# A causal self-attention stage reordered on all engines, in a decoder kernel of two layers

**Profile.** One profiled execution on the slowest core, in us unless ns is written; L12 is line 12 of the kernel. 1 busy time (PEld: TensorE's weight loads), 2 busy tenths in 40 slices (PEclk: granted clock), 3 DMA queues, 4 the chain that ended last, 5 costly groups with the idle time before them and its releaser, 6 DMA issues.

```text
span 375.1 us, 6433 instructions; the slowest of 8 cores (364.0 to 375.1 us)
## 1 busy us (share of the span) xinstructions
PE 322.8 (86%) x1794; PEld 222.6 (59%) x1794; DVE 221.2 (59%) x537; ACT 129.5 (35%) x312; POOL 96.0 (26%) x112
## 2 busy tenths in 40 slices
PE   2998998898899988887877998897769989999992
PEld 1554324233233665566666866784439879999981
DVE  2754233432324175846676785244337999999994
ACT  0320232222224202432267421040106646666660
POOL 2740011110123303000243000006005545555520
PEclk9997569655658678969899998999999999999997
DMA  7995000000000000000000006001204456655200
GB/s 182 312 297 198 0 2 1 2 1 0 2 0 3 0 0 1 2 0 3 0 0 3 0 1 198 0 0 40 87 0 125 136 146 172 176 165 180 90 16 29
DMA packets 13826, 24.09 MB, mean 64 GB/s; under 512 B 2072, under 2 KB 8032, under 8 KB 13408
## 3 DMA queue, kind: packets, MB, share of 16 engines
q1 hardware_dynamic: 13792, 23.68, 21.0%
HBM read 23.41 MB, written 0.26 MB: 63 GB/s over the span
## 4 chain that ended last, share of the span: by engine, by line
PE 67%; DVE 15%; issue 9%; ACT 4%; DMA 2%; POOL 1%; DVEq 1%; POOLq 0%; SPq 0%; ACTq 0%
PE bank L446 9%; PE bank L328 6%; PE bank L404 6%; PE bank L744 6%; PE bank L745 5%; PE bank L746 5%; PE bank L455 4%; PE bank L598 3%; PE bank L333 3%; PE bank L412 2%; PE bank L383 2%; PE bank L418 2%; PE bank L678 2%; DMA W<-in_weights 2%; DVE stats L1063 1%
## 5 line engine op out<-in xcount | busy, mean ns | idle before, releaser
L1164 DVE TENSOR_REDUCE nm<-bank 128x1 f32<-128x128 f32 (+3 forms) x64 | 28.5, 487 | 50.9 <-PE bank L412 50.9
L1046 POOL TENSOR_TENSOR w13l<-fbuf,w13h 128x512 fp32r<-128x512 f32 x36 | 46.8, 1302 | 40.1 <-ACT w13h L910 38.7
L404 PE MATMUL bank<-r_a 32*128 32x128 f32 (+3 forms) x128 | 45.5, 677 | 0.1
L446 PE MATMUL bank<-r_a 32*128 32x512 f32 (+3 forms) x128 | 41.1, 703 | 4.3 <-DVE r_a L1170 3.0
L744 PE MATMUL bank<-XTh,w13h 128*128 128x256 f32 x144 | 40.9, 284 | 1.8 <-DVE XTl L1459 1.8
L745 PE MATMUL bank<-XTh,w13l 128*128 128x256 f32 x144 | 40.8, 283 | 0.0
L746 PE MATMUL bank<-XTl,w13h 128*128 128x256 f32 x144 | 40.7, 283 | 0.0
L810 ACT ACTIVATE r_b<-bank 128x512 f32<-128x512 f32 (+1 forms) x32 | 14.6, 489 | 47.3 <-PE bank L446 47.1
L1513 DVE TENSOR_TENSOR w2l<-fbuf,w2h 128x256 fp32r<-128x256 f32 x36 | 29.0, 807 | 1.1 <-ACT w2h L916 0.3
L744 PEld LDWEIGHTS bank<-XTh,w13h 128*128 128x128 f32 x144 | 27.6, 192 | 2.0 <-issue 2.0
L746 PEld LDWEIGHTS bank<-XTl,w13h 128*128 128x128 f32 x144 | 27.6, 192 | 0.0
(11 more groups left out here) (216 smaller groups left out, 642.0 us busy)
## 6 DMA issues: line engine op xcount, KB each, us to landing
fbuf<-in_experts SPq DMA_DIRECT2D x36, 256.0 KB, 3.1
fbuf<-in_experts SPq DMA_DIRECT2D x36, 128.0 KB, 2.6
fbuf<-in_f SPq DMA_DIRECT2D x1, 2304.0 KB
W<-in_weights SPq DMA_DIRECT2D x1, 1544.0 KB, 21.0
W<-in_weights SPq DMA_DIRECT2D x1, 1280.0 KB, 10.9
W<-in_weights SPq DMA_DIRECT2D x1, 776.0 KB, 12.9
BR<-in_rows SPq DMA_DIRECT2D x1, 516.0 KB, 16.0
XT<-in_xt SPq DMA_DIRECT2D x2, 256.0 KB, 5.1
```

The source lines that it names most:

```text
L404: mm(bank[n % RING][:, 0:P * (g + 1)], Q2[t][heads(i), g * P:(g + 1) * P], K2[t][heads(i), 0:P * (g + 1)], start=True, stop=True)
L446: mm(bank[4 + m % RING][:, 0:S - P * kb_], K2[t][heads(i), P * kb_:P * (kb_ + 1)], Q2[t][heads(i), P * kb_:S], start=True, stop=True).then ...
L1046: pool.tensor_tensor(w13l[:, c % N13], raw13[:, c % NR], w13h[:, c % N13].bitcast(F32), ALU.subtract)\
L1164: V.tensor_reduce(nm[t % 2][:, at_:at_ + 1], bank[n % RING][:, 0:cols], AX.X, ALU.max)\
```

**Starting point.**

- time, median of 3 runs (lowest to highest): 376.73 us (375.84 to 376.92)
- the profiled execution's own time: 376.67 us
- its span on the slowest core, core 1: 375.1 us
- spans of the 8 cores: 364.0 to 375.1 us
- TensorE busy, core 1: 322.8 us (86%)
- VectorE / ScalarE / GpSimd busy, core 1: 221.2 / 129.5 / 96.0 us
- chain that ended last, by engine: PE 67%; DVE 15%; issue 9%; ACT 4%; DMA 2%

**Computes.**

```python
x = inputs @ W_qkv + b_qkv
x = x.reshape(Bv, HEADS, Sv, -1)
q, k, v = jnp.split(x, 3, axis=-1)
scale = (2 * HIDDEN) ** (-0.5)
qk = jnp.einsum('bhse,bhte->bhst', q, k) * scale
mask = jnp.triu(jnp.full((Sv, Sv), -jnp.inf, dtype=qk.dtype), k=1)
attn = jax.nn.softmax(qk + mask, axis=-1)
sa = jnp.einsum('bhst,bhte->bhse', attn, v).reshape(Bv, Sv, -1)
return sa @ W_out + b_out
...
x = _layernorm(x + _L0_attn_ref(x, L0_attn_W_qkv, L0_attn_b_qkv, L0_attn_W_out, L0_attn_b_out), axis=-1)
```

**Change tried.** In a step of the main loop, the work between two steps moves between its two pairs of heads: after the first pair's products TensorE does `weighted`, `turn_maxima` and `turn_sums`, then `fill`, then the second pair. VectorE empties bank 7 (`attended_in`) ahead of the first pair's maxima, the rest of `attended` after them, and `put_maxima` stands ahead of the second pair's maxima. In the opening, the projections of tiles 2 and 3 and the turns of the values are spread over the score groups 0 to 3 of tile 0; the fills of groups 1 to 3 are left out and three stand ahead of `turn_maxima(0)`. The last tile gets a fill ahead of every second shifted product. Biases and the first part of the constants are loaded ahead of the key and value weights, and ScalarE does a one-column exponent first. The strings ORDER are changed too, for all four engines.

```diff
@@ -46,6 +46,8 @@
 RING = 3
 LEAD = NJ + 1
 SCORE_ORDER = (2, 3, 0, 1)
+Q_BANK = (0, 1, 3, 3)
+FILLERS = 1
...
     "pe": (
-          "0111011111111111111110110001001110001001101000011100011001101011110100010010011000100101100101010100"
-          "11101111110100001011111"),
...
@@ -290,9 +295,10 @@
                         .then_inc(group[h]["xt_in"], 16)
                     if h == 0:
                         load_weights("a_q", "a_kv", "w_aq")
+                        sp.dma_start(BC[:, :], cols).then_inc(s["w_bc"], 16)
+                        sp.dma_start(K[:, 0:K_FIRST], consts[:, 0:K_FIRST]).then_inc(s["w_c"], 16)
                         load_weights("a_kv", "x0_k", "w_akv")
-                        sp.dma_start(BC[:, :], cols).then_inc(s["w_bc"], 16)
-                        sp.dma_start(K[:, :], consts).then_inc(s["w_c"], 16)
+                sp.dma_start(K[:, K_FIRST:], consts[:, K_FIRST:]).then_inc(s["w_c2"], 16)
...
@@ -366,17 +372,23 @@
                 def heads(i):
                     return slice(HT * i, HT * i + HT)
 
-                def project(t):
+                def project_queries(t):
                     h, u = divmod(t, HN)
                     if u == 0:
                         pe.wait_ge(group[h]["xt_in"], 16)
                     if t == 0:
                         pe.wait_ge(s["w_aq"], 16)
-                    pe.wait_ge(s["a_pad"], t + 1)
+                    if t < 3:
+                        pe.wait_ge(s["a_pad"], t + 1)
+                    else:
+                        pe.wait_ge(s["a_qr"], 3)
                     for k in range(KC):
-                        last = mm(bank[t][:, :].rearrange("p (c e) -> p c e", e=2 * DH)[:, :, 0:DH],
+                        last = mm(bank[Q_BANK[t]][:, :].rearrange("p (c e) -> p c e", e=2 * DH)[:, :, 0:DH],
                                   XT[h][:, k, u * P:(u + 1) * P], w("a_q")[:, k, :], start=(k == 0), stop=(k == KC - 1))
                     last.then_inc(s["a_tq"], 1)
+
+                def project_keys(t):
+                    h, u = divmod(t, HN)
                     if t == 0:
                         pe.wait_ge(s["w_akv"], 16)
                     for k in range(KC):
@@ -399,7 +411,7 @@
                     n = HPT * group_ + SCORE_ORDER.index(i)
                     if n >= RING:
                         pe.wait_ge(s["a_mx"], n - RING + 1)
-                    else:
+                    elif n < 2:
                         pe.wait_ge(s["a_qr"], n + 1)
                     mm(bank[n % RING][:, 0:P * (g + 1)], Q2[t][heads(i), g * P:(g + 1) * P],
                        K2[t][heads(i), 0:P * (g + 1)], start=True, stop=True)
@@ -415,17 +427,18 @@
                 def fill(n):
                     if n < HPT * GROUPS:
                         pe.wait_ge(s["a_mx"], n - RING + 1)
-                        mm(bank[n % RING][:, :], identb[:], causalb[:].unsqueeze(1).to_broadcast([P, 4, P]),
-                           start=True, stop=True)
+                        for _ in range(FILLERS):
+                            mm(bank[n % RING][:, :], identb[:], causalb[:].unsqueeze(1).to_broadcast([P, 4, P]),
+                               start=True, stop=True)
 
                 def scores(group_):
-                    for pair in (SCORE_ORDER[0:2], SCORE_ORDER[2:4]):
-                        for i in pair:
+                    for j in (0, 2):
+                        for i in SCORE_ORDER[j:j + 2]:
                             score(group_, i)
-                        for i in pair:
+                        for i in SCORE_ORDER[j:j + 2]:
                             hide_later(group_, i)
-                        if group_ >= 1:
-                            fill(HPT * group_ + (4 if i == SCORE_ORDER[3] else 2))
+                        if group_ == NJ:
+                            fill(HPT * group_ + j + 2)
 
                 def turn_maxima(t):
                     pe.wait_ge(s["a_mx"], HPT * NJ * (t + 1))
@@ -435,7 +448,7 @@
                         pe.wait_ge(s["a_sat"], t - 1)
                     tr(bank[3][:, 0:P], nm[t % 2][:], ident).then_inc(s["a_nt"], 1)
 
-                def shifted(t, kb_, i):
+                def shifted(t, kb_, i, fill_first=False):
                     m = HPT * (NJ * t + kb_) + i
                     if kb_ == 0 and i == 0:
                         pe.wait_ge(s["a_qm"], t + 1)
@@ -443,6 +456,9 @@
                         pe.wait_ge(s["a_ex"], m - RING + 1)
                     elif m == 0:
                         pe.wait_ge(s["a_v"], NT)
+                    if fill_first:
+                        mm(bank[4 + m % RING][:, :], identb[:], causalb[:].unsqueeze(1).to_broadcast([P, 4, P]),
+                           start=True, stop=True)
                     mm(bank[4 + m % RING][:, 0:S - P * kb_], K2[t][heads(i), P * kb_:P * (kb_ + 1)],
                        Q2[t][heads(i), P * kb_:S], start=True, stop=True).then_inc(s["a_st"], 1)
 
@@ -473,9 +489,10 @@
                     for kb_ in range(NJ):
                         for i in range(HPT):
                             yield
-                            shifted(t, kb_, i)
-                        yield
-                        weighted(NJ * t + kb_ - 1)
+                            shifted(t, kb_, i, fill_first=i % 2 == 0)
+                            if i == 1:
+                                yield
+                                weighted(NJ * t + kb_ - 1)
                         if kb_ == 2:
                             yield
                             turn_sums(t - 1)
@@ -632,32 +649,44 @@
                     last.then_inc(g["d_v"], 1)
 
 
-                for t in range(3):
-                    project(t)
-                project(3)
+                for t in range(2):
+                    project_queries(t)
+                    project_keys(t)
                 values(0)
-                for n in range(NJ):
-                    scores(n)
-                    if n + 1 < NT:
-                        values(n + 1)
+                scores(0)
+                project_queries(2)
+                scores(1)
+                project_keys(2)
+                values(1)
+                scores(2)
+                project_queries(3)
+                project_keys(3)
+                scores(3)
+                values(2)
+                for n in range(HPT * NJ, HPT * NJ + 3):
+                    fill(n)
                 turn_maxima(0)
-                scores(NJ)
+                scores(4)
+                values(3)
                 for n in range(GROUPS - NJ):
                     t, kb_ = divmod(n, NJ)
-                    for i in range(HPT):
-                        shifted(t, kb_, i)
-                        if n + LEAD < GROUPS:
-                            score(n + LEAD, SCORE_ORDER[i])
-                            if i % 2:
-                                hide_later(n + LEAD, SCORE_ORDER[i - 1])
-                                hide_later(n + LEAD, SCORE_ORDER[i])
-                                fill(HPT * (n + LEAD) + i + 1)
-                    if n:
-                        weighted(n - 1)
-                    if kb_ == NJ - 1:
-                        turn_maxima(t + 1)
-                    if kb_ == 2 and t:
-                        turn_sums(t - 1)
+                    ahead = n + LEAD
+                    for j in (0, 2):
+                        for i in (j, j + 1):
+                            shifted(t, kb_, i)
+                            if ahead < GROUPS:
+                                score(ahead, SCORE_ORDER[i])
+                        if ahead < GROUPS:
+                            for i in (j, j + 1):
+                                hide_later(ahead, SCORE_ORDER[i])
+                        if j == 0:
+                            if n:
+                                weighted(n - 1)
+                            if kb_ == NJ - 1:
+                                turn_maxima(t + 1)
+                            if kb_ == 2 and t:
+                                turn_sums(t - 1)
+                        fill(HPT * ahead + j + 2)
                 interleave("pe", half)
 
                 def keep_warm(n, spare=bank[3]):
@@ -883,17 +912,21 @@
                         A(qT[h][:, blk, :], m_[0][:, blk * HALF:(blk + 1) * HALF], ACT.Identity,
                           bias=col("d_q")[:, blk:blk + 1], scale=1.0 / D).then_inc(g["d_q"], 1)
 
-                for t in range(3):
+                act.wait_ge(s["a_pad"], 5)
+                A(first[:], nm[0][:, 0:1], ACT.Exp)
+                act.wait_ge(s["w_c"], 16)
+                key_side(0)
+                key_side(1)
+                value_side(0)
+                for t in range(2, NT):
                     key_side(t)
-                value_side(0)
-                key_side(3)
-                for t in range(1, NT):
-                    value_side(t)
+                    value_side(t - 1)
+                value_side(NT - 1)
                 for n in range(GROUPS - NJ):
```

(86 more changed lines are left out.)

**Estimate beforehand.** It took TensorE's one in-order queue in the attention stage as the bound: 7 us from stops plus 0.8 us from the opening less 2 us in the last tile, 5.8 us gained, giving 371.0 us, between 365 and 377.

**Effect.** The time fell from 376.59 us to 361.43 us (medians of 10 runs each: 375.84 to 377.29 before, 353.44 to 378.87 after). The profiled execution took 354.7 us, its slowest core (6) 353.1 us, the eight cores 346.5 to 353.1 us.

A forecast was written before the change was run, and what follows sets the result against it.

The forecast's parts named there:

- The stops' own time: Attention stage, core 1: TensorE's short stops for VectorE total 8.4 us; about 7 us of them would go.
- the fourth tile's write: Writing the fourth tile's maxima into the queries: a further stop of about 1.0 us, counted within the 8.4 us.
- The clock "adds spread": All cores: equal work ended 9.3 us apart at different clocks; moved work could shift falls either way; no term in sum.
- The last tile's eight fills: Last tile: eight more fills cost 4.2 us at most, part falling into waits for exponents, so about 2 us lost.
- The opening gains 0.8 us: Opening: six fills go, three come, up to 1.6 us less; new short stops eat about half, leaving 0.8 us.
- The strongest other side: Weighted sum waits for exponents and mask: 0.5 us in 12 steps, 6 us; about 379 us; slower given 0.14.

**Why the prediction was right in its direction and wrong in its size.**

The main cause of the 22 us is the new order of the main loop, which gave about 18 of them, and most of what it gave is clock. With the new loop alone in the kernel before, the time was 359.12 us (ratio 0.952, 0.947 to 0.957). Two stops of TensorE in a tile, 1.63 us for the sums' bank and 1.05 us for the maxima's write, are gone, and with them most falls of the granted clock to half.

- *The stops' own time: I counted 7 of 8.4 us as gone.* Nearly right. At the full clock a tile with both stops went from 18.64 to 15.9 us, 2.7 us, the sum of the two. But the first tile has neither stop inside it, and TensorE did not wait at the fourth tile's write, for which I had added 1.0 us. With the clock full throughout, three tiles take 52.0 us in the old order (from the kernel after with the old loop put back) and 45.7 us in the new, 6.3 us less, and the last tile gives 0.6 us of it back: about 6 us.
- *The clock "adds spread" and can shift "either way".* This is the step that failed. I saw cores end 9.3 us apart with their clock, and took it for noise around an unchanged mean: the sum had nothing for it. It was an effect of what the change removes. On the slowest core the three tiles went from 73.1 to 49.9 us, 23.2 us; 6.3 of it come at the full clock, the other 16.9 us go with stretches at half clock that no longer come. That the stops brought them is shown by a kernel with all orders as before: with 37 useless matmuls put into the same stops, tiles kept their 18.6 us, the clock was full from 56 us to the end of the loop on every core, and the kernel took 364.97 us (ratio 0.961, 0.953 to 0.970). More work in the same stops was faster.
- *The last tile's eight fills lose about 2 us.* Wrong in sign, as far as the last tile shows it. With them left out of the new kernel, four cores whose full clock was 1.00 took 26.1 to 28.5 us for the last tile, at half clock for much of it, instead of 22.7. Where the clock holds anyway the new last tile, fills and new order together, does cost 3.4 us (19.3 us on five cores of the kernel with the new loop alone). But the slowest core sets the time, and its last tile took 27.5 us with the new loop alone and 22.7 us with the whole change. I had costed the fills by their duration only, and at 0.528 us, a mean of 0.38 us at the full clock and 0.63 us at half.
- *The opening gains 0.8 us.* It gained nothing in time: the first shifted product started at 39.4 to 41.1 us before and 39.7 to 43.7 us after. On the two latest cores (1 and 6) TensorE's clock was at half from about 20 to 27 us, while projections were still to be done. What I overlooked is that on three other cores it stayed full through the first tile, which it did on none before. The slowest core was not one of them.
- *The strongest other side, 0.5 us a step lost because the weighted sum waits for exponents and mask.* It waited 0.9 us in 41 us of core 0, some ten steps: 0.1 us a step.

The chain of waits was enough for the first 6 us. The rest could be read in the trace of the kernel before, too: the same tile took 18.64 us on one core and 25.93 us on another, at mean clocks of 1.00 and 0.62. These 7.3 us are more than both stops. The Trainium skill, in "TensorE: Matmul & The Clock Gate", section "HAM oscillation — how this bites in real kernels", describes a kernel whose waits between short bursts of matmuls send the clock back to half again and again. By that rule a change that takes waits out gains more than the waits; the trace agrees in the direction, with waits of at most 1.6 us here.

Fewer stops alone do not hold the clock. With the new order and without the loop's 21 fills the kernel took 365.61 us (ratio 0.970, 0.958 to 0.983, against 0.942 for the whole change): the tile shrank to 15.04 us where the clock held, but on four of eight cores the clock was at half well into the loop, and on two others, the slowest among them, it fell in the last tile. What stays open: why a given stop brings the clock down on one core and not on another (core 0 kept 1.00 through a tile with both stops), and how the remaining 4 us of the whole change split between the last tile's fills, the opening, the loads and ORDER. The gains do not simply add: with the old loop put back into the new kernel the five times ran from 365.57 to 380.81 us, so the other parts may hold the clock for part of the loop even with the stops in it.

**What to carry to other kernels.**

When cores that do the same work end at different times with different granted clocks, take one repeated unit of work and compare its time at full and at half clock: the difference, times the number of tiles that the change frees of falls, is a term of the sum, not spread. Where TensorE is the bound, look for its regular short stops and put products that are ready behind each request, and serve the request first on the other engine. Cost a matmul that is never read by what the clock does without it, in a trace, not by its length.

**What the hardware showed that I had not expected.**

- Stops of 1.0 and 1.6 us every 19 us were enough to go with falls of the clock from 2.4 to 1.2 GHz (1.00 to 0.50 in the rows) that lasted from 3 to 24 us.
- The clock also falls, or does not come back, without the long stops, when the filling bf16 matmuls are left out of these 32-row float32 products: on 4 of 8 cores without the loop's fills (on one, TensorE was busy 27.90 of 28 us at 0.50), and, without the last tile's, on all 4 cores whose full clock was 1.00. With one 128x512 bf16 matmul after each pair of heads (0.22 us each where they follow one another) the clock was full in the second and third tile on all eight cores. In the last tile waits of 0.3 to 0.7 us remained without its fills, so there a stop and a missing fill are not told apart as the cause.
- Eleven matmuls a tile put into the stops (seven of them in 1.67 us, 0.24 us each) did not lengthen the tile: it took 18.6 us at the full clock with them and without.
